# A relational layer of a graph network: deeper rings beside the left products, and right-half sums as one fp32 product a tile

### What is the reference?

```python
def _rgcn(x, edge_index, edge_type, weight, root, bias):
    src, dst = (edge_index[0], edge_index[1])
    msgs = x[src]
    out = x @ root + bias
    n = x.shape[0]
    for r in range(weight.shape[0]):            # 8 relations
        mask = (edge_type == r).astype(x.dtype)
        sums = jax.ops.segment_sum(msgs * mask[:, None], dst, num_segments=n)
        cnt = jax.ops.segment_sum(mask, dst, num_segments=n)
        mean = sums / jnp.maximum(cnt, 1.0)[:, None]
        out = out + mean @ weight[r]
    return out
u = _rgcn(x, edge_index, edge_type, weight, root, bias)
z = jnp.concatenate([u, x], axis=1) @ w_gate + b_gate
h = jnp.tanh(u) * z + x * (1.0 - z)
```

### What does the change do?

Beside the left products, the ring of marked rows grows from 4 to 8 and that of the fetched tables from 2 to 4; a pass of counting takes 15 products in place of 16, 12 tiles beside each of 14, so that the last five products have no counting beside them. The one store of the layer's input to memory, 5 MB ahead of the first weights, becomes ten stores beside the second ten products, and the bias is loaded beside products 30 to 39. In the sums of the right half VectorE writes the one-hot matrix with the edge's scale in it, and one fp32 product takes the gathered rows as they are: ScalarE's three activations and VectorE's low part fall away for these tiles. GpSimd gathers into a buffer again once the product has read it, in place of once VectorE has. In all sums a wait on the sum before takes the place of a drain.

```diff
@@ -2127,20 +2127,20 @@
 
             LEFT = range(0, NR * T)
             with ExitStack() as s3:
-                WIDE, PASSES, PER_PASS, OCTETS, RING = 2 * R, T // 2, NR * T // (T // 2), NT // 8, 2
+                WIDE, PASSES, PER_PASS, OCTETS, RING = 2 * R, T // 2, 15, NT // 8, 4
                 sb3 = lambda n, s, d=F32: s3.enter_context(nc.sbuf_tensor(f"pairs_{n}", s, d))
                 sem3 = lambda n, **k: semaphore(nc, s3, f"pairs_{n}", **k)
                 nodes, zeros = sb3("nodes", [SLOT, N], F16), sb3("zeros", [SLOT, R], BF16)
-                ends, starts = sb3("ends", [SLOT, RING, 8, R], BF16), sb3("starts", [SLOT, PACK, WIDE], BF16)
+                ends, starts = sb3("ends", [SLOT, RING, 8, R], BF16), sb3("starts", [SLOT, 8, WIDE], BF16)
                 counts = sb3("counts", [R, 2, T, R])
                 pair_ps = s3.enter_context(nc.psum_tensor("pairs_ps", [R, T, 256], F32))
                 numbered, zeroed, taken = sem3("numbered"), sem3("zeroed"), sem3("taken")
                 counts_out, c_fetched = sem3("counts_out", pool_dma=True), sem3("c_fetched", pool_dma=True)
                 ends_in = lanes(nc, s3, "pairs_ends_in", RING, pool_dma=True)
-                built, counted = lanes(nc, s3, "pairs_built", PACK), lanes(nc, s3, "pairs_counted", PACK)
-                shares = [12] * 3 + [11] * 12 + [0]
+                built, counted = lanes(nc, s3, "pairs_built", 8), lanes(nc, s3, "pairs_counted", 8)
+                shares = [12] * 14 + [0]
                 first = [sum(shares[:n]) for n in range(PER_PASS + 1)]
-                assert first[-1] == NT and len(shares) == PER_PASS
+                assert first[-1] == NT and len(shares) == PER_PASS and PASSES * PER_PASS < NR * T
                 with nc.Block() as block:
                     @block.gpsimd
                     def _(pool):
@@ -2154,7 +2154,7 @@
 
                         for e in range(PASSES * OCTETS):
                             if e >= RING:
-                                pool.wait_ge(counted[PACK - 1], 2 * (e - RING + 1))
+                                pool.wait_ge(counted[7], e - RING + 1)
                             o = e % OCTETS
                             pool.dma_start(ends[:, e % RING, :, :].rearrange("p j s -> p (j s)"),
                                            K.hot_table[:, 8 * o * R:8 * (o + 1) * R]).then_inc(ends_in[e % RING], 16)
@@ -2170,16 +2170,16 @@
 
                     @block.sync
                     def _(sp):
-                        sp.dma_start(kept[:, D:2 * D].rearrange("(t p) d -> p t d", p=R), K.X[:, :, :]).then_inc(x_kept, 16)
                         for q in range(W, KC):
                             load(sp, q)
                         load_for(sp, 2)
                         for n in LEFT:
                             load_for(sp, n + 3)
-                            if n == 2 * T:
-                                sp.wait_ge(x_kept, 16)
-                                for t in range(T):
-                                    sp.dma_start(U[:, t, :], I["L1_gnn_bias"].unsqueeze(0).broadcast_to([R, D])).then_inc(bias_in, 16)
+                            if T <= n < 2 * T:
+                                sp.dma_start(kept_rows(n % T, D, 2 * D), K.X[:, n % T, :]).then_inc(x_kept, 16)
+                            if 3 * T <= n < 4 * T:
+                                sp.wait_ge(x_kept, 16 * T)
+                                sp.dma_start(U[:, n % T, :], I["L1_gnn_bias"].unsqueeze(0).broadcast_to([R, D])).then_inc(bias_in, 16)
                             store(sp, n)
                         for u in range(2):
                             sp.wait_ge(stored[u], 16 * NR * T // 2)
@@ -2193,9 +2193,9 @@
                             empty(act, n)
                             high(act, n + 2)
                             p = n // PER_PASS
-                            if n % PER_PASS == PER_PASS - 2:
-                                for u in range(PACK):
-                                    act.wait_ge(counted[u], (p + 1) * NT // PACK)
+                            if p < PASSES and n % PER_PASS == PER_PASS - 2:
+                                for u in range(8):
+                                    act.wait_ge(counted[u], (p + 1) * OCTETS)
                                 if p:
                                     act.wait_ge(counts_out, 16 * p)
                                 act.activation(counts[:, :, :, :], pair_ps[:, :, 0:WIDE].rearrange("p b (a s) -> p a b s", a=2), ACT.Copy
@@ -2204,21 +2204,21 @@
                     @block.tensor
                     def _(pe):
                         def count(p, j):
-                            e, f, u = p * OCTETS + j // 8, p * NT // PACK + j // PACK, j % PACK
-                            if u == 0:
+                            e, u = p * OCTETS + j // 8, j % 8
+                            if j % PACK == 0:
                                 count.packed = pe.value_load(K.dst_tile[0:1, j // PACK:j // PACK + 1])
                             b = nc.s_assert_within((count.packed >> (4 * (j % PACK))) & 15, 0, T - 1, skip_runtime_bounds_check_because=
                                                    "sort_edges clamps each packed number to the node tiles there are")
-                            pe.wait_ge(built[u], f + 1)
-                            if j % 8 == 0:
+                            pe.wait_ge(built[u], e + 1)
+                            if u == 0:
                                 pe.wait_ge(ends_in[e % RING], 16 * (e // RING + 1))
-                            pe.matmul(pair_ps[:, ds(b, 1), 0:WIDE].rearrange("p a c -> p (a c)"), ends[:, e % RING, j % 8, :], starts[:, u, :],
+                            pe.matmul(pair_ps[:, ds(b, 1), 0:WIDE].rearrange("p a c -> p (a c)"), ends[:, e % RING, u, :], starts[:, u, :],
                                       start=False, stop=False, skip_group_check=True).then_inc(counted[u], 1)
 
                         pe.wait_ge(zeroed, 1)
                         for n in LEFT:
                             p, i = n // PER_PASS, n % PER_PASS
-                            if i == 0:
+                            if i == 0 and p < PASSES:
                                 if p:
                                     pe.wait_ge(taken, p)
                                 for k in range(T // 2):
@@ -2226,16 +2226,16 @@
                                               K.ident4b[:, :, :].rearrange("p a c -> p (a c)"), start=True, stop=False, skip_group_check=True)
 
                             def between(m):
-                                if m % 2 and m // 2 < shares[i]:
+                                if m % 2 and p < PASSES and m // 2 < shares[i]:
                                     count(p, first[i] + m // 2)
                             product(pe, n, between)
 
                     @block.vector
                     def _(dve):
                         def mark(p, j):
-                            f, u = p * NT // PACK + j // PACK, j % PACK
-                            if f:
-                                dve.wait_ge(counted[u], f)
+                            e, u = p * OCTETS + j // 8, j % 8
+                            if e:
+                                dve.wait_ge(counted[u], e)
                             dve.tensor_scalar(starts[:, u, :], nodes[:, p * WIDE:(p + 1) * WIDE], rec[:, j, SRCF:SRCF + 1],
                                               None, ALU.is_equal).then_inc(built[u], 1)
 
@@ -2245,8 +2245,9 @@
                         dve.wait_ge(numbered, 1)
                         for n in LEFT:
                             low(dve, n)
-                            for j in range(shares[n % PER_PASS]):
-                                mark(n // PER_PASS, first[n % PER_PASS] + j)
+                            if n < PASSES * PER_PASS:
+                                for j in range(shares[n % PER_PASS]):
+                                    mark(n // PER_PASS, first[n % PER_PASS] + j)
                             split_for(dve, n)
 
             with ExitStack() as s3:
@@ -2274,7 +2275,7 @@
                                 for u in range(2):
                                     pool.wait_ge(stored[u], 16 * NR * T)
                             if s >= GR:
-                                pool.wait_ge(halved, s - GR + 1)
+                                pool.wait_ge(halved if s - GR < NT else summed, s - GR + 1)
                             pool.indirect_dma_start(g[:, s % GR, :], None, Y[v],
                                                     bass.IndirectOffsetOnAxis(ap=K.by_dst[:, j, YROW:YROW + 1], axis=0)
                                                     ).then_inc(gathered[s % GR], 16)
@@ -2305,7 +2306,8 @@
                             empty(act, n)
                             high(act, n + 2)
                             for s in tiles(n + 2):
-                                prepare(s)
+                                if s < NT:
+                                    prepare(s)
 
```

(13 more changed lines are left out.)

### What does the profiler show before the change?

The page is one execution under the profiler, slowest core; times in us unless marked ns, Lnnn a source line. Parts: engine busy times, 40 slices in busy tenths (PEclk is TensorE's granted clock), DMA queues, the critical chain, the costliest instruction groups (busy, mean ns, idle before and its releaser), DMA issues. The chain is left out here.

```text
span 5013.3 us, 52963 instructions
## 1 busy us (share of the span) xinstructions
PE 3468.8 (69%) x15494; PEld 2430.0 (48%) x15494; DVE 2867.6 (57%) x4872; ACT 1361.4 (27%) x2236; POOL 1340.9 (27%) x1371
## 2 busy tenths in 40 slices
PE   1417767440497889899998889588615788844883
PEld 1216656220364666677775554346613432344772
DVE  4039965758564555577778865735575237433542
ACT  1012200243121222466666770112111100012431
POOL 4746657000043441232224430000000027202101
PEclk8759875665798999999999999798856899956996
DMA  2037724100233333455544541110200137216663
GB/s 73 3 91 192 172 75 134 34 0 4 75 115 118 108 108 116 131 160 152 156 139 136 147 146 77 39 42 32 54 4 8 45 96 199 69 41 166 217 221 126
DMA packets 223988, 504.13 MB, mean 101 GB/s; under 512 B 58520, under 2 KB 72408, under 8 KB 222385
## 3 DMA queue, kind: packets, MB, share of 16 engines
q0 software_dynamic: 105936, 250.80, 18.9%
q1 hardware_dynamic: 117825, 250.46, 15.2%
HBM read 407.79 MB, written 93.12 MB: 100 GB/s over the span
## 5 line engine op out<-in xcount | busy, mean ns | idle before, releaser
L2123 PE MATMUL l_ps<-l_w_high,l_left_high 128*125 128x512 f32 x1600 | 662.7, 414 | 122.3 <-DVE l_left_low L2091 122.0
L2123 PE MATMUL l_ps<-l_w_low,l_left_high 128*125 128x512 f32 x1600 | 662.6, 414 | 0.0
L2123 PE MATMUL l_ps<-l_w_high,l_left_low 128*125 128x512 f32 x1600 | 661.7, 414 | 0.0
L2278 POOL DMA_INDIRECT l1s_g<-Y,by_dst x336 | 326.3, 971 | 605.9 <-DVE l1s_g_low L2334 549.9
L2123 PEld LDWEIGHTS l_ps<-l_w_high,l_left_high 128*125 128x125 f32 x1600 | 301.9, 189 | 218.9 <-issue 151.7
L2239 DVE TENSOR_SCALAR pairs_starts<-pairs_nodes,by_dst 128x250 bf16<-128x250 f16 x840 | 230.8, 296 | 248.2 <-PE pairs_ps L2215 245.1
L2123 PEld LDWEIGHTS l_ps<-l_w_low,l_left_high 128*125 128x125 f32 x1600 | 302.2, 189 | 72.8 <-issue 2.0
L2123 PEld LDWEIGHTS l_ps<-l_w_high,l_left_low 128*125 128x125 f32 x1600 | 302.6, 189 | 71.2 <-issue 1.6
L2083 ACT ACTIVATE l_out<-l_ps 125x512 f32<-125x512 f32 x180 | 107.1, 595 | 764.3 <-PE l_ps L2123 725.6
L2347 DVE TENSOR_TENSOR X<-X,l1s_ps 125x512 f32 x336 | 231.1, 688 | 135.9 <-issue 127.7
L2091 DVE TENSOR_TENSOR l_left_low<-l_XT,l_left_high 128x1000 fp32r<-128x1000 f32 x200 | 239.2, 1196 | 121.1 <-ACT l_left_high L2087 94.2
(11 more groups left out here) (676 smaller groups left out, 7661.4 us busy)
## 6 DMA issues: line engine op xcount, KB each, us to landing
f_w<-in_L_ffn_w_dram SPq DMA_DIRECT2D x24, 2048.0 KB, 8.3
Y<-l_out SPq DMA_DIRECT2D x160, 250.0 KB
l_w<-in_L_gnn_weight_dram SPq DMA_DIRECT2D x128, 256.0 KB, 5.3
pairs_ends<-hot_table POOLq DMA_DIRECT2D x105, 250.0 KB, 3.4
f_results<-f_y SPq DMA_DIRECT2D x24, 500.0 KB
X<-in_x_dram SPq DMA_DIRECT2D x2, 5000.0 KB
l_gate_rows_in<-l_kept SPq DMA_DIRECT2D x10, 1000.0 KB
pair_count<-pairs_counts POOLq DMA_DIRECT2D x5, 1220.7 KB
```

The lines of the kernel that those rows point to most:

```text
L2123: last = pe.matmul(ps[u][:, :], a, b, start=m == 0, stop=m == len(todo) - 1)
L2278: pool.indirect_dma_start(g[:, s % GR, :], None, Y[v], bass.IndirectOffsetOnAxis(ap=K.by_dst[:, j, YROW:YROW + 1], axis=0)).then_inc(gathe ...
```

### What were the times without the change?

| what | value |
|---|---|
| time before, median of 3 runs | 5006.04 us (5002.89 to 5014.45) |
| the profiled execution: time, span | 5015.4 us, 5013.3 us |
| busy share of the span: PE, DVE, ACT, POOL | 69%, 57%, 27%, 27% |
| first and last start of a matmul of the layer's products | 1362.8 us, 2969.3 us |
| first and last start of the gathers of Y | 2052.9 us, 2959.4 us |

### Did it help?

Change in run time: -3.5%.

The changed kernel takes 4831.92 us (median of 4 runs, 4829.74 to 4835.03), the kernel before 5009.49 us beside it: 0.9647 of the time, with a 95% interval of 0.963 to 0.9663, so 177.6 us less. The prediction said 4850 us, 4810 to 4915 us.

A forecast was written before the change was run, and what follows sets the result against it. TensorE was taken as the longest worker but kept waiting; 38 + 110 + 15 = 163 us less gives 4843 us, and with a little for new waits 4850 us, range 4810 to 4915 us, chance 0.95 faster.

The forecast's parts named there:

- The earlier start: Before the first product: VectorE waits 38.2 us for weights queued behind the 5 MB store; moving it returns about 38 us.
- The left products: Left products: steps take 8.5 us against 6.9 us of TensorE work; most stalls go, some 110 us over 80 steps.
- The floor: Left products: TensorE's own work per step, 24 fp32r matmuls in 5.6 us plus twelve counts, 6.9 us in all.
- late tables: Left products: waits for tables are part of the 1.6 us between; doubled rings give fetches three octets to land.
- The ring of marks: Left products: VectorE's low part is stuck behind marks at most four ahead, part of the 1.6 us; the ring doubles.
- The last 40 products: Right half's sums: VectorE relieved of the low part, steps near 9.9 and 9.0 us; at best 17 x 1.6 us, counted 15.
- The price of the fp32 product: Last 40 products: a sum costs TensorE 0.86 us against 0.46 us for two fp32r products, 67 us more work.
- The slower way that the prediction named: Last 40 products: fp32 sums add 67 us to waits that stay, left stage unchanged; about 5035 us; slower has chance 0.03.
- DMA could not carry the faster left products: Left products, part of the slower case: the stage keeps its pace for want of DMA; no size of its own.

### Why was the prediction right in sum, and where it was wrong?

The change takes 177.6 us away. The main cause is that TensorE hardly waits beside the left products any more: by the two traces these give 117.3 us and their earlier start 35.4 us, together 152.7 of the 185.4 us between the spans. Within that, put back one at a time in the changed kernel, the table ring of two cost 76 us, the mark ring of four 53 us, the one 5 MB store in front 31 us and the bias in one burst 29 us. The kernel before, timed beside these runs, was 3 to 4 us slower than beside the change, so each price is good to a few us. They make 189 us, more than the 152.7 us, so they cannot be added up as shares of the gain. Why is not shown: both rings small together was not run, nor were the shorter passes (15 products in place of 16) alone.

- The earlier start: 38 us were forecast from VectorE's wait for the first weights, which queued behind the 5 MB store. With the store back in front the first low part came at 1363.7 us in place of 1325.1 us, and the kernel took 31 us longer. Right.
- The left products: 110 us were forecast, as the distance between a mean step of 8.5 us and TensorE's own 6.9 us, and 117.3 us came. The floor was right: the usual step of the changed kernel is 6.9 us. Of the two causes that the prediction named, late tables were right: with the table ring of two the left products take 648.0 us in the trace in place of 575.1 us. The other was that VectorE's low part for the next product is stuck behind marks that may run only four ahead. The 100.5 us that TensorE waited for low parts in the kernel before do not show that. Of these 47.0 us fell ahead of the first product, 26.08 us on one step behind the ten bias loads, and 22.86 us at the end of the left products, where the next stage waited for the last store of counts (GpSimd's own wait for it is 24.0 us); the other twelve waits make 4.6 us. The waits for tables are mostly four long ones (35.0 of 46.7 us), each two products into a new pass, where a table fetch stood behind the store of a pass's counts. The six long waits of the kernel before, ahead of the first matmul that they held up:

```profile
1506.50 0.46 PE L2215 MATMUL pairs_ps<-pairs_starts,pairs_ends 128*125 128x250 bf16 x1 [9.47 <-DMA pairs_ends<-hot_table]
...
1581.58 0.76 PE L2123 MATMUL l_ps<-l_w_high,l_left_high 128*125 128x512 f32 x1 [26.08 <-DVE l_left_low L2091]
...
1669.47 0.46 PE L2215 MATMUL pairs_ps<-pairs_starts,pairs_ends 128*125 128x250 bf16 x1 [8.96 <-DMA pairs_ends<-hot_table]
...
1801.34 0.46 PE L2215 MATMUL pairs_ps<-pairs_starts,pairs_ends 128*125 128x250 bf16 x1 [9.22 <-DMA pairs_ends<-hot_table]
...
1928.58 0.46 PE L2215 MATMUL pairs_ps<-pairs_starts,pairs_ends 128*125 128x250 bf16 x1 [7.33 <-DMA pairs_ends<-hot_table]
...
2052.37 0.76 PE L2123 MATMUL l_ps<-l_w_high,l_left_high 128*125 128x512 f32 x1 [22.86 <-DVE l_left_low L2091]
```

  So an average of 8.5 us was read as a steady stall of every step, and that the sum came out near is in part luck. One step of 34.7 us came from the ten bias loads, which held SyncE's queue for over 30 us ahead of a product's store; the prediction does not name them, though they were in the diff. Four steps took 17 to 19 us behind the stores of counts. The last five products, now free of counting, also overlap the last such store: from product 75 to product 80 the low parts are 39.0 us apart where they were 58.5 us. The bias step and this end make some 47 of the 117.3 us, and the prediction has neither.
- The ring of marks: four deep again it cost 53 us, with a usual step of 8.0 us, so the changed kernel needs more than four. That is a price with 12 tiles counted beside a product and the tables in time. The kernel before counted 11 beside most products, with a usual step of 7.6 us; what four marks cost there was not run, and its waits show little of it.
- The last 40 products: 15 us were forecast, because the fp32 product relieves VectorE of the low part, and 24.2 us came. The prediction put the most that its steps could give at 27 us and took 15 without a reason; in the event the usual steps came down to TensorE's own time, 9.9 us with the root and 9.0 us behind it, as the prediction had it. The relief is enough for that: with the drains back and the fp32 product kept the kernel took 4835.57 us, the same as the change. But it is not needed: with the sums as two fp32r products again, and only the waits in place of drains, the kernel took 4819.88 us, 12 us less than the change as made, 8.7 us of them in this stretch of the trace. So either edit alone ends VectorE's hold on these steps, the wait does it better, and the fp32 product is a loss beside it. The prediction passed over the replaced drain, although in the last 40 products of the kernel before VectorE stood for 60.4 us with no named releaser ahead of the additions (total, times, longest, from 2604 to 2970 us):

```profile
DVE X L2347 <- issue: 60.4, 162, 1.1
```

- The price of the fp32 product, 0.86 us against 0.46 us for two fp32r ones, was right (0.86 us from sum to sum), and so was the floor that it sets: TensorE was busy for 180.00 of 180.00 us. It is why the change stops at 360.1 us in this stretch, where two fp32r products with the waits reach 351.4 us. (A product with four fp32r sums makes 7.4 us by the prediction's own prices, 5.6 + 4 x 0.46, and not its 7.5; nothing hangs on it.) The Trainium skill, "FP8 and Floating Point Precision", TensorE Precision Notes, has true fp32 as four passes through the array; the trace comes near that, 0.86/0.23 = 3.7 times one fp32r matmul.
- The slower way that the prediction named, fp32 sums that add their whole 67 us to waits that stay, did not come: TensorE's waits in this stretch went. That DMA could not carry the faster left products did not come either: it moved 155 GB/s there, up from 113.

### What carries over to other kernels?

Before a mean step time or a total of waits is taken as a steady stall, list the steps and the longest waits: here three of fifteen waits held 95.9 of 100.5 us. The long steps named a burst of loads on the queue that also issues stores, and a fetch behind a large store on the same queue; spreading the one and fetching four ahead of the other was worth more than anything done to the arithmetic. A ring through which two engines follow each other also sets how early the follower's later work can start, here the next product's operand. When one edit has moved the bound to another engine, a second edit to the old one may be worth nothing, as the wait was beside the fp32 product: price each alone, and keep the one that puts no new work on the engine that is the bound.

### What did the runs show of the hardware?

- A drain written ahead of an addition on VectorE left mostly 0.28 to 0.36 us of idle, and cost 0.45 us from addition to addition; in its place a wait on a semaphore that the addition before had set, with one operation between the two, left none. The Trainium skill, "VectorE: DVE Perf Modes", The DRAIN you can't avoid, measures that a semaphore after each of eight copies costs nothing extra; the trace agrees (the addition that waits starts 0.67 us after the start of the operation ahead of it, which lasts 0.74 us).
- Stalls went with a lower clock. In the kernel before, after TensorE had stood for 1.43 and 0.46 us within 4 us, its granted clock over the next 3 us was 0.52 of full speed, about the lower level (1.2 of 2.4 GHz), and fp32r matmuls followed each other at 0.43 us in place of 0.23 us:

```profile
2641.00:2644.00 3.00, 3.00 (x9) 2.32 (x8) 2.28 (x5) 0.67 (x2) 1.55 (x3) 0.52 0.44 104
```

  In the changed kernel the granted clock of the last 40 products is 1.00 throughout. Among the left products it was 0.93 before (1450 to 1900 us) and 0.98 after (1400 to 1800 us), so part of what these gained is clock; how much was not separated.
- Ten loads of 500 KB each, issued one behind another, kept SyncE's queue for 33.33 us, although no instruction in that stretch waited for their data.
